# Attention scores, maxima and probabilities x values: the order of TensorE's work laid down score by score

## The edit

The phases of eight slots are replaced by tables: after each score number, `AFTER` lists in turn how many units and how many pv steps follow (even places units, odd places pv). In a middle group pv stands in four blocks: one step after score 5, one after score 12, three after score 19, three after score 28 (counted from 0 in the group; the last block ends with the group's own two masked steps). The places of the shift, of the turn of y, and of the heads, rows and projection jobs are given as score numbers too. The last two groups have mostly single pv steps, twice two, and the last three stand after the last score. Arithmetic, tiles, banks and buffers are the same, and so is the number of each kind of instruction. Loops of ScalarE and VectorE are rewritten to the same order. The diff, its core:

```diff
-    SLOTS = 2 * GROUP
-    TURN_AT = 4
-    SHORT = PER_GROUP - 1
-    PROJECT_AT, LO_AT = 5, 4
-
-
-    UNITS_IN = [[1, 1, 1, 1, 1, 1, 1, 0, 2], [0, 1, 1, 1, 1, 1, 1, 0, 3],
-                [1, 1, 1, 1, 1, 1, 1, 0, 3], [1, 0, 0, 0, 1, 1, 1, 1, 3]]
-    FIRST_UNITS_IN = [[2, 1, 2, 1, 2, 1, 2, 1, 3], [2, 1, 1, 1, 1, 1, 1, 1, 3]]
-    assert len(UNITS_IN) == PER_GROUP and sum(sum(counts) for counts in UNITS_IN) == NU
-    UNITS_OF, given = [], NU + EARLY
-    for phase in range(PHASES):
-        UNITS_OF.append([])
-        for count in (FIRST_UNITS_IN[phase] if phase < len(FIRST_UNITS_IN) else UNITS_IN[phase % PER_GROUP]):
-            UNITS_OF[phase].append([divmod(number, NU) for number in range(given, min(given + count, NU * NG))])
-            given += count
-
-    STEPWISE_FROM = max(phase for phase in range(PHASES) if any(UNITS_OF[phase])) + 1
+    FIRST_AFTER = [(), (2,), (1,), (1, 1, 2), (1,), (2,), (), (1, 1, 1), (3,), (1,), (1,), (1, 1, 1), (1,), (), (3,), (),
+                   (2,), (1,), (1, 2), (1,), (2,), (1,), (2,), (1, 1, 1), (3,), (1,), (), (2, 2, 2), (1,), (2,)]
+    GROUP_AFTER = [(1,), (0, 1, 1), (1,), (1,), (2,), (2,), (), (1,), (1, 1, 1), (1,), (1,), (1,), (2,), (1,), (1,), (1, 3),
+                   (1,), (1,), (2,), (), (3,), (), (), (1,), (2, 3, 2), (1,), (), (2,), (2,)]
+    LAST_AFTER = [(), (), (0, 1), (2,), (), (1,), (3,), (), (0, 1, 1), (1,), (2,), (), (2,), (1,), (1,), (0, 1), (), (1,),
+                  (), (0, 1), (), (), (), (0, 2), (), (), (), (), (), (0, 2), (), (), (), (0, 1), (), (), (), (), (), (0, 1),
+                  (), (), (), (0, 1), (), (), (), (0, 1), (), (), (), (0, 1), (), ()]
+    PER = len(SCORES) // NG
+    assert len(FIRST_AFTER) == PER + 1 and len(GROUP_AFTER) == PER and len(LAST_AFTER) == 2 * PER - GROUP
+    AFTER, given, steps = {}, NU + EARLY, 0
+    for number, counts in enumerate(FIRST_AFTER + (NG - 3) * GROUP_AFTER + LAST_AFTER, GROUP - 1):
+        AFTER[number] = []
+        for turn, count in enumerate(counts):
+            if turn % 2 == 0:
+                AFTER[number].append([divmod(given + k, NU) for k in range(count)])
+                given += count
+            else:
+                AFTER[number].append(range(steps, steps + count))
+                steps += count
+    assert given == NU * NG and steps == ALL - 3
+
+
+    SHIFT_BEFORE = {PER * n + 20: n + 1 for n in range(1, NG - 2)}
+    SHIFT_BEFORE.update({22: 1, PER * (NG - 2) + 24: NG - 1})
+    TURN_BEFORE = {PER * n + 27: n - 1 for n in range(1, NG - 2)}
+    TURN_BEFORE.update({PER * (NG - 2) + 32: NG - 3, PER * (NG - 1) + 13: NG - 2})
+    HEADS_BEFORE, RESIDUAL_BEFORE, PROJECT_BEFORE = PER * GROUPS + 29, PER * GROUPS + 31, PER * GROUPS + 30
+    NORM_BEFORE, SCALE_BEFORE = PER * (GROUPS + 1) + 17, PER * (GROUPS + 1) + 26
+    ROWS_BEFORE, ROWS_LO_BEFORE = PER * (GROUPS + 1) + 29, PER * (GROUPS + 1) + 31
...
-            for p in range(PHASES):
-                done, at = divmod(p, PER_GROUP)
-                stepwise = p >= STEPWISE_FROM and (at < PER_GROUP - 1 or p == PHASES - 1)
-                if at == 2 and done + 1 < NG:
-                    shift_job(done + 1)
-                for j in range(SLOTS):
-                    for n, u in UNITS_OF[p][j]:
-                        unit(n, u)
-                    if at == 0 and j == TURN_AT and done > 0:
-                        turn_y(done - 1)
-                    if done == GROUPS and at == SHORT and j == 0:
-                        turn_heads(0)
-                    if done == GROUPS and at == SHORT and j == PROJECT_AT:
-                        project(0)
-                    if done == GROUPS + 1 and at == SHORT and j == 0:
-                        turn_rows(0)
-                    if p == 0 and j == GROUP:
-                        pv(0)
-                    scores(2 * p + 1 + j // GROUP, j % GROUP)
-                    if stepwise and j == GROUP - 1:
-                        if p == PHASES - 1:
-                            up(0, 1)
-                        pv(2 * p)
-                for n, u in UNITS_OF[p][SLOTS]:
-                    unit(n, u)
-                if p == PHASES - 2:
-                    up(0, 0)
-                if p > 0 and not stepwise:
-                    pv(2 * p)
-                pv(2 * p + 1)
-
-
+            for number in range(GROUP - 1, len(SCORES)):
+                if number in SHIFT_BEFORE:
+                    shift_job(SHIFT_BEFORE[number])
+                if number in TURN_BEFORE:
+                    turn_y(TURN_BEFORE[number])
+                if number == HEADS_BEFORE:
+                    turn_heads(0)
+                if number == PROJECT_BEFORE:
+                    project(0)
+                if number == ROWS_BEFORE:
+                    turn_rows(0)
+                if number >= GROUP:
+                    scores(*SCORES[number])
+                for turn, jobs in enumerate(AFTER[number]):
+                    for job in jobs:
+                        if turn % 2 == 0:
+                            unit(*job)
+                        else:
+                            pv(job)
+
+            up(0, 0)
+            for s in range(ALL - 3, ALL):
+                pv(s)
+            up(0, 1)
...
             shift_rows(0)
             for k in range(GROUP):
                 exp(0, k)
-            for p in range(PHASES):
-                done, at = divmod(p, PER_GROUP)
-                if at == 0 and done > 0:
-                    copy_y(done - 1)
-                if at == 2 and done + 1 < NG:
-                    shift_rows(done + 1)
-                for j in range(SLOTS):
-                    if done == GROUPS and at == SHORT and j == 0:
-                        copy_heads(0)
-                    if done == GROUPS + 1 and at == SHORT and j == 0:
-                        rows_hi(0)
-                    exp(2 * p + 1 + j // GROUP, j % GROUP)
+            for number in range(GROUP - 1, len(SCORES)):
+                if number in SHIFT_BEFORE:
+                    shift_rows(SHIFT_BEFORE[number])
+                if number == HEADS_BEFORE:
+                    copy_heads(0)
+                if number == ROWS_BEFORE:
+                    rows_hi(0)
+                if number >= GROUP:
+                    exp(*SCORES[number])
+                for s in [s for jobs in AFTER[number][1::2] for s in jobs]:
+                    if s % STEPS == STEPS - 1:
+                        copy_y(s // STEPS)
```

More of the change, by code:

```diff
@@ L64, in layer @@
     ALL = NG * STEPS
-    PHASES, PER_GROUP = ALL // 2, STEPS // 2
-    assert STEPS % 2 == 0
     QUARTERS = 4
@@ L154, in layer @@
     RING += [("unit", 1, u) for u in range(AHEAD, EARLY)]
[L155 to L166, removed]
+    for number in range(GROUP - 1, len(SCORES)):
+        if number in SHIFT_BEFORE and shift_in_ring(SHIFT_BEFORE[number]):
+            RING.append(("shift", SHIFT_BEFORE[number], 0))
+        if number in TURN_BEFORE and turns_in_ring(TURN_BEFORE[number]):
+            RING.append(("turn", TURN_BEFORE[number], 0))
+        if number == HEADS_BEFORE:
+            RING.append(("heads", 0, 0))
+        if number == ROWS_BEFORE:
+            RING.append(("rows", 0, 0))
+        for turn in AFTER[number][0::2]:
+            RING += [("unit", n, u) for n, u in turn]
     RING_PLACE = {entry: k for k, entry in enumerate(RING)}
@@ L1293, in _ @@
             dve.wait_ge(gate_set, 1)
[L1294 to L1297, removed]
+            for number in range(GROUP - 1, len(SCORES)):
+                if number in TURN_BEFORE:
+                    scale_y(TURN_BEFORE[number])
+                if number == RESIDUAL_BEFORE:
+                    residual(0)
+                if number == NORM_BEFORE:
+                    norm_rows(0)
+                if number == SCALE_BEFORE:
+                    scale_rows(0)
+                if number == ROWS_LO_BEFORE:
+                    rows_lo(0)
+                for turn in AFTER[number][0::2]:
+                    for n, u in turn:
                         reduce_unit(n, u)
@@ L1300, in _ @@
                             shift_parts(n)
[L1301 to L1310, removed]
             scale_y(NG - 1)
```

## What the kernel has to compute

```python
q, k, v = heads(x @ Wq + bq), heads(x @ Wk + bk), heads(x @ Wv + bv)
att = where(causal, q @ k.T * scale, -inf)          # 256 x 256
y = softmax(att) @ v
attc = heads(x @ Wcq + bcq) @ heads(ctx @ Wck + bck).T * scale   # 256 x 1601
y = y + softmax(attc) @ heads(ctx @ Wcv + bcv)
x = x + tanh(g_xattn) * (y @ Wp + bp)
```

## The kernel as it stood

| what | value |
|---|---|
| median of 3 runs | 281.7 us |
| profiled execution: time, span | 281.72 us, 280.0 us |
| TensorE busy | 270.2 us (96%) |
| VectorE busy | 210.8 us (75%) |
| ScalarE busy | 186.5 us (67%) |
| GpSimd busy | 119.6 us (43%) |
| mean granted clock, cores | 0.991 to 1.000 |
| chain that ended last | PE 83%, DVE 10%, ACT 3% |
| largest lines of that chain | scores L523 20%, pv L604 16%, units L571 15% |

### One profiled run, no edit

The page is one execution under the profiler, slowest core; times in us unless marked ns, Lnnn a source line. Parts: engine busy times, 40 slices in busy tenths (PEclk is TensorE's granted clock), DMA queues, the critical chain, the costliest instruction groups (busy, mean ns, idle before and its releaser), DMA issues.

```text
span 280.0 us, 5400 instructions; the slowest of 8 cores (278.4 to 280.0 us)
## 1 busy us (share of the span) xinstructions
PE 270.2 (96%) x1993; PEld 184.8 (66%) x1993; DVE 210.8 (75%) x569; ACT 186.5 (67%) x370; POOL 119.6 (43%) x131
## 2 busy tenths in 40 slices
PE   8989989999999999999999999999999899999994
PEld 3477956656766756766666666675455599888882
DVE  6479999998888977988888899997010154746996
ACT  1357306655776756876677566686899758988880
POOL 7395759424912930770680456150240142001540
PEclk9999999999999999999999999999999979999999
DMA  5446929912007005104402500300320000054001
GB/s 124 114 113 137 166 72 188 143 30 85 4 0 212 5 0 160 57 2 102 118 0 52 165 2 1 87 0 0 88 77 0 2 0 0 4 130 172 1 2 37
DMA packets 8837, 18.56 MB, mean 66 GB/s; under 512 B 1791, under 2 KB 4576, under 8 KB 8810
## 3 DMA queue, kind: packets, MB, share of 16 engines
q1 hardware_dynamic: 8810, 18.21, 26.7%
HBM read 11.07 MB, written 2.18 MB: 47 GB/s over the span
## 4 chain that ended last, share of the span: by engine, by line
PE 83%; DVE 10%; ACT 3%; issue 2%; POOL 0%; DVEq 0%; ACTq 0%; POOLq 0%
PE ps_s L523 20%; PE ps_y L604 16%; PE ps_a L571 11%; DVE max_x L1093 6%; PE ps_m L571 4%; PE ps_a L709 3%; PE ps_a L710 3%; PE ps_a L713 3%; PE ps_m L776 3%; PE ps_s L742 2%; PE ps_s L740 2%; PE ps_s L739 2%; PE ps_s L661 2%; PE ps_a L577 2%; ACT probs L924 1%
## 5 line engine op out<-in xcount | busy, mean ns | idle before, releaser
L1093 DVE TENSOR_REDUCE max_x<-ps_a 128x1 f32<-128x400 f32 (+1 forms) x189 | 98.8, 567 | 8.9 <-PE ps_a L571 8.3
L924 ACT ACTIVATE probs<-ps_s 128x512 f32<-128x512 f32 x154 | 80.5, 613 | 21.4 <-PE ps_s L523 21.0
L523 PE MATMUL ps_s<-q,kx 128*128 128x512 f32 x223 | 93.2, 429 | 0.0
L571 PE MATMUL ps_a<-kx,q 128*128 128x400 f32 (+1 forms) x189 | 68.1, 374 | 1.9 <-issue 1.2
L523 PEld LDWEIGHTS ps_s<-q,kx 128*128 128x128 f32 x223 | 41.2, 188 | 26.1 <-ACT probs L924 11.1
L1399 POOL TENSOR_SCALAR q<-q_rows,head_mask 128x512 fp32r<-128x512 f32 (+1 forms) x32 | 47.0, 1486 | 6.0 <-DMA q_rows<-q_parts 6.0
L924 ACT ACTIVATE k_parts<-ps_s 128x512 f32<-128x512 f32 x69 | 36.5, 615 | 9.2 <-PE ps_s L523 8.8
L1093 DVE TENSOR_REDUCE max_x<-ps_m 128x1 f32<-128x400 f32 (+1 forms) x67 | 38.0, 567 | 6.0 <-PE ps_m L571 6.0
L571 PEld LDWEIGHTS ps_a<-kx,q 128*128 128x128 f32 x189 | 35.7, 190 | 9.0 <-DVE max_x L1093 3.2
L604 PE MATMUL ps_y<-probs,v 128*9 128x256 f32 (+1 forms) x576 | 37.0, 380 | 0.1
L1410 POOL TENSOR_SCALAR_AFFINE_SELECT probs<-probs 128x512 f32<-128x512 f32 x11 | 7.0, 638 | 68.2 <-ACT probs L924 68.2
(11 more groups left out here) (210 smaller groups left out, 430.8 us busy)
## 6 DMA issues: line engine op xcount, KB each, us to landing
ctx_in<-in_ffn_w SPq DMA_DIRECT2D x8, 512.0 KB, 4.4
kx<-k_rows SPq DMA_DIRECT2D x12, 232.1 KB, 3.4
kx<-k_parts SPq DMA_DIRECT2D x9, 232.1 KB, 4.8
k_rows<-up_lo SPq DMA_DIRECT2D x3, 512.0 KB, 9.7
q_rows<-q_parts SPq DMA_DIRECT2D x21, 64.0 KB, 2.6
q<-gate_rows SPq DMA_DIRECT2D x2, 512.0 KB, 7.0
probs<-gate_rows SPq DMA_DIRECT2D x2, 512.0 KB, 8.6
q<-shift_t SPq DMA_DIRECT2D x8, 64.0 KB
```

What stands on the lines that cost most here:

```text
L523: pe.matmul(out, chunk, rows, start=True, stop=True).then_inc(scores_ready, 1)
L571: mm = pe.matmul(out[:, 0:width], q_n[:, i, CROSS, qt * P:(qt + 1) * P], kx[:, g, k0:k0 + width], start=True, stop=True)
L924: act.activation(out, score_banks[score_bank(number)].rearrange("p (i n) -> p i n", n=width), ACT.Exp, scale=SCALE).then_inc(exp_done, 1)
L1093: nc.vector.tensor_reduce(out, src, AX_X, ALU.max).then_inc(unit_reduced, 1)
```

## Timing with the edit

New time over old: 0.969, so faster.

The new kernel takes 272.34 us (median of 4 runs, 272.05 to 273.22) against 281.56 us before in the same session: ratio 0.969, 95% interval 0.967 to 0.971, so 9.2 us or 3.1% faster. One of the four runs before was slow (304.89 us), and ratio and interval leave it out.

The account below looks back on a forecast made before the run. TensorE, busy all 22.66 us of a group, was taken as the bound. Removing 1.0 us of waits against 0.2 for masks nets 0.8 to 0.9 over roughly six groups, 5 us: 277.0 us, range 274.0 to 281.5.

Parts of the forecast that it names:

- the old group's score waits are bank waits: In a four-head group, scores wait for ScalarE to free one of three banks, about 1.3 us beyond 0.23 each.
- about 1.0 of 1.3 us a group would go: In a group's chain, moving where ScalarE catches up was to remove 1.0 of the 1.3 us of score waits.
- The row cited for it: Profile row on weight loads before scores: their idle time was said to be ended mostly by ScalarE's exponentials.
- the short blocks placed early would be what does it: Short pv blocks after scores 5 and 12 let ScalarE catch up before three banks fill; 1.0 us a group expected.
- the masked steps at the end of the long block would show 0.2 us a group: Second long block's masked steps directly follow their last score; GpSimd masks take 0.64 us each, about 0.2 showing a group.
- the 0.8 to 0.9 forecast: Net gain per group, in us: 1.0 of score waits removed, against about 0.2 for the masked steps.
- the number of blocks, and so 4 x 0.2 us for leaving them, would stay: Four pv blocks a group before and after, each costing 0.2 us to leave, so this cost stays.
- roughly six groups x 0.8 to 0.9: Net gain taken over five full groups and parts of two, roughly six, giving 5 us for the kernel.
- the last two groups, paced by ScalarE, keep their time: In the last two groups ScalarE sets the pace, so no time was to be gained there.
- The rival, VectorE starved by the three-step blocks: VectorE starves about 1.5 us twice a group, becoming the bound at 23.0 us: 284 us; chance of over 2% slower 0.04.

## Review

### Why the prediction was right in its direction and wrong in size

**The main cause.** The new order takes out waits for PSUM banks that hid in a TensorE counted as 96% busy. TensorE fills three banks with scores, which ScalarE's exponentials empty, and four with units, which VectorE's maxima empty; between them stand the blocks of probabilities x values (pv). In a middle group of four heads, scores waited 1.28 us for ScalarE before and 0.22 after, and the group fell from 22.67 to 21.70 us. In the first group it was units that waited for VectorE, and its new table took 2.4 us out. From the first exponential to the last that is 8.7 us of the 9.2. At equal work it is about 3.2 us up to score 20 of the second group, 3.9 in the next four groups' length, and 1.2 in the rest, counted to the last pv step.

**That the old group's score waits are bank waits, and that about 1.0 of 1.3 us a group would go: right.** With exponentials of half the columns in the old order, the group fell to 21.56 us and its score waits to 0.04, with no change of the order. In the new order 1.06 us of these waits went. The row cited for it shows less than was said: of 26.1 us of idle time before the scores' weight loads it names 11.1 as ended by exponentials, not most. The trace has 5.8 more, ended by exponentials into another buffer (k_parts), 16.9 in all.

**That the short blocks placed early would be what does it: wrong as told.** With the new pv blocks and the units spread as before, the score waits were 0.98 us again and the kernel took 281.8 us. What keeps TensorE from running ahead of ScalarE is the spread of the units: the old order laid two scores in a row with no unit between them and heaped three units behind. The blocks matter for the other bank ring. With the new units and the old pairs, score waits stayed low at 0.29, but units waited for VectorE, and the kernel took 280.2 us; with maxima of half the columns 0.7 us a group came back. With one half of the change in the middle groups, and both ends new, the kernel is 0 to 1.4 us faster than before, with both 9.2 us.

**That the masked steps at the end of the long block would show 0.2 us a group: no.** The chain after has the last block as 1.42, 0.43 and 0.22 us, with no wait in front of the last two pieces (0.43 and 0.22 before as well). That made the net 0.97 us a group, over the 0.8 to 0.9 forecast.

**That the number of blocks, and so 4 x 0.2 us for leaving them, would stay: right that it stays.** The chain shows it three times a group before and after (0.38 us for a unit after a block against 0.18 elsewhere, 0.43 for a score against 0.23). Behind the fourth block stands the shift's transpose, 0.26 us both times.

**The first group was counted like a part of an ordinary one: wrong, the largest miss.** It had waits of another kind: two units and one in turn after each score came faster than VectorE reduced them, and TensorE waited for it from the second unit on (1.5 us in one piece of the chain). With its old table alone the kernel took 275.5 us, 3.1 more, and the stretch up to score 20 of the second group was back at 40.4 us from 38.0. At equal work that stretch, 1.7 groups long, gained 3.2 us, where 0.97 a group makes 1.6. So the step that failed in the sum was "roughly six groups x 0.8 to 0.9": six times 0.97 is 5.8 us, and the first group, whose chain hadn't been read, held 1.6 more.

**That the last two groups, paced by ScalarE, keep their time: near, but not as told.** From exponential 165 to the last the time fell from 42.95 to 40.39 us, but the new order does nearly two pv steps of about 0.95 us outside this stretch. Counted to the end of the last pv step and at equal work it gained 1.2 us, where about 1 belongs to the part up to the last unit. ScalarE was 95% busy only late. Earlier, after the last unit, the old chain followed it over nine exponentials for 5.1 us; yet with exponentials of half the columns that piece left the chain, and the stretch fell by only 0.9 us. With the old table for the last two groups alone the kernel took 275.0 us, 2.65 more, of which 2.0 in this stretch. A part of that is a shift left at the new place, whose DMA stands in the chain with 2.35 us.

**The rival, VectorE starved by the three-step blocks, about 3 us a group and 284 us: not so.** The 1.5 us of idle time set for each of two blocks was too much by its own terms (a block of 2.8 us less 2.0 of reductions is 0.8). Measured, VectorE idles 1.4 and 0.6 us behind the two blocks, but in the whole group 21.69 - 19.42 = 2.3 us, where it was 22.66 - 20.03 = 2.6 before, and no piece of VectorE stands in the chain of the middle group.

**What stays open.** Putting all five middle groups back, but for the jobs of the first sequence, took the kernel to 280.8 us, 8.5 us, though the three ordinary groups among them explain 3.0. Another 2.5 us fell on the group with the first sequence's heads and projection (25.16 us instead of 22.64, and even in the kernel before only 23.60, as that run kept some jobs of the first sequence at their new places), 1.5 on the stretch after it and 0.9 on the one in front. The parts aren't additive, and the seam after the middle wasn't taken apart. Not all of the 9.2 us is the order's. In the profiled execution before, three cores had TensorE's clock at 0.50 for 3.4 us in the expert stage, and needed 62.4 to 62.6 us from the last exponential to the end; the other five, and all eight after, needed 61.2 to 61.5. The slowest core was one of the three. Of the 31 fast runs of the kernel before that were taken beside the experiments, 30 have a core with a mean clock of 0.994 or less; of the new kernel's four only the longest has (273.22 us). So up to about 1 us hangs on this clock, and no experiment says whether the order has a part in it.

### What to carry to other kernels

When a pipelined engine looks fully busy, take the cheapest time of each kind of instruction from the chain of waits and sum what the others take beyond it; that sum, by what ends it, is what an order may give back (here 1.06 of 1.28 us). Do it for the first and last stretches separately, not for one middle period multiplied. When stretches of two orders are compared, count the work in each: nearly two pv steps done elsewhere made a gain of 1.2 us look like 2.6. And the length of another engine's piece in the chain is not its price, since the first engine works under it: 5.1 us of ScalarE cost at most 0.9. The Trainium skill, page "Perfetto Trace Analysis", section "Optimization Strategy", says that the same gap repeated can mean too little PSUM for the next tile; here the same pair of scores came back three times a group (0.79, 0.80 and 0.66 us), and with the three banks kept, spreading the producer's other work over them removed it. An order that feeds two consumers must be tried as a whole: here each half of it in the middle groups left waits at one of the two rings, and the kernel within 1.4 us of the old time.

### What was not expected of the hardware

Moving the place at which each unit falls by one, together with a turn of four transposes, changed a middle group from 22.7 to 23.1 us. In the chain of the longer one self units, whose reduction takes VectorE 0.9 instead of 0.5 us, come as the first unit after three of the pv blocks and take 1.40 us a group instead of 0.85; whether that or the turn is the cause wasn't tested. And the granted clock fell to 0.50 of full speed (1.2 GHz) on three of eight cores for 3.4 us around 228 us before, in the expert stage, which no change here touches. On one of them TensorE had been busy 4.14 of 5.09 us in the stretch ahead:

```profile
219.91:225.00 5.09, 4.14 (x33) 3.70 (x33) 1.90 (x8) 3.63 (x11) 0.00 (x0) 1.00 0.02 3
225.00:230.00 5.00, 4.78 (x32) 4.57 (x32) 2.91 (x13) 2.09 (x7) 2.08 (x4) 0.76 0.00 0
```

Another core, with TensorE busy 4.14 of the same 5.09 us, kept 1.00, and so did one with 4.52, while the other two that fell had 4.67 and 4.65. So the busy share of that stretch doesn't tell them apart.
